# A decoder block on one core: undivided weighted values in self attention, and the half of the rows with which maxima units begin

## The chip, the cores and the metric

The kernel runs on one core of one Trainium2 chip. The metric is device time in microseconds for one execution, from the inputs in device memory to the output there. TensorE (PE in the rows) multiplies into PSUM, 8 banks of 128x512 fp32; its weight loads have rows of their own (PEld). VectorE (DVE), ScalarE (ACT) and GpSimd (POOL) work on SBUF, the first two on PSUM as well. SyncE (SP) issues all transfers of this kernel, in one queue.

## The reference, cut to what matters

```python
def _attend(q, k, v, mask):
    scale = jax.lax.rsqrt(jnp.asarray(D_K, q.dtype))
    logits = jnp.einsum('bhqd,bhkd->bhqk', q, k) * scale
    if mask is not None:
        logits = jnp.where(mask, logits, jnp.asarray(NEG_INF, logits.dtype))
    w = jax.nn.softmax(logits.astype(jnp.float32), axis=-1).astype(q.dtype)
    return jnp.einsum('bhqk,bhkd->bhqd', w, v)

nx = _ln(x, ln1_scale, ln1_bias)
qkv = nx @ W_qkv                       # x: (4, 1024, 256), 16 heads of 16
ctx = _attend(q, k, v, causal)
x = x + heads_together(ctx) @ W_self_out
nx = _ln(x, ln2_scale, ln2_bias)
q = _heads(nx @ W_q, B, L)             # k, v from encoder_output @ W_kv, (4, 154, 256)
x = x + heads_together(_attend(q, k, v, None)) @ W_cross_out
nx = _ln(x, ln3_scale, ln3_bias)
return x + jax.nn.relu(nx @ W1 + b1) @ W2 + b2
```

## The kernel before, in words

Four batches of 1024 tokens go through five stages, one behind the other: A (normalize, queries, keys and values of both attentions), self attention, C (output projection of self attention, residual, normalize, queries of cross attention), cross attention, and E (output projection, residual, feed forward). Each engine has its own list of instructions, written out by hand; semaphores alone tie the lists together. What stands behind a waiting instruction on its engine waits too.

**Self attention** works on 16 units v (4 batches by 4 groups of 4 heads), one per window. The 128 rows of the array are used as two halves of 64: head i of a unit has its keys and queries in half i % 2, and matmuls of different halves can run side by side. A window has 12 steps s. A step is one block of 128 keys against up to 512 queries; steps 0 to 3 are the first half of the queries (512, 384, 256 and 128 wide), steps 4 to 11 the second (five of 512, then 384, 256, 128). Per step TensorE makes four scores (`scores`, L792) in a ring of three banks, ScalarE takes their exponential (`slot`, L1056), GpSimd masks the diagonal blocks (L1521), and two steps later (LAG) TensorE weighs the values with them (`weigh`, L811). The weighing adds into one accumulator bank: for each of the 4 heads 16 weighted values and the sum of the weights. Between the scores stand, at the places `units_at` (place = 5 s + i), 20 units that find the row maxima of the unit v + 2: matmuls of scores without exponential (`max_tile`, L674 and L682) and a maximum on VectorE (L1170). The maxima turn through TensorE (L695) and come back as two more rows of the queries (`rows`).

When the accumulator holds one half of the queries (step 3 or 11), VectorE transposes it in blocks of 32 into oT (`turn_sums`, L1260), which frees the bank, and inverts the sums (`invert`, L1265); GpSimd multiplies (`divide`, L1530); when two units stand side by side in oN, VectorE transposes back (`turn_back`, L1272), and SP stores the context (`store`).

**Stage C** works in halves n of 512 tokens. TensorE transposes the normalized tokens (L643), projects the context of the next batch's half (`project_c`, L845) and makes queries (L648). VectorE adds the residual (L1323), takes moments (L1145, L1150) and normalizes (L1156); GpSimd computes the deviation (`deviation`, L1463 and L1465). The first batch's projection runs in the last two windows of self attention (`ahead_c`). SP stores the sum and loads the next batch's tokens and context (`load_dense`, L524) once the residual is done.

**Cross attention** has 16 windows of 4 steps with 6 maxima units each, through the same functions.

## Time and profile before

| | |
|---|---|
| median of 2 runs | 1042.08 us (1041.97 to 1042.2) |
| the profiled execution | 1036.45 us |
| its span | 1034.6 us |
| TensorE busy, mean granted clock | 983.1 us (95%), 0.981 |
| VectorE, ScalarE, GpSimd busy | 751.6, 646.1, 246.9 us |
| moved by transfers | 123.48 MB |

The span is the time from the first to the last instruction; the execution takes a little longer. A busy share is an average over five stages with different limits. Ends of matmuls are modelled, so that a busy TensorE may wait for a part of that time; its weight loads show more plainly when a semaphore let it go on.

### The profile page before, as it was taken

To read this page: it belongs to the slowest core of one execution; us is meant where nothing else is said; L and a number is where in the kernel's file an instruction comes from. 1 tells how busy PE (TensorE), PEld (TensorE's weight loads), DVE (VectorE), ACT (ScalarE), POOL (GpSimd) and SP (SyncE) were. 2 spreads that over 40 slices of the span, in tenths; PEclk is the share of its full clock that TensorE was granted. 3 is DMA by queue.
4 is the path that set the end of the run, shared out by engine and by line. 5 is a ranking of instruction groups with operands and counts; after the bars stand their busy time and mean duration, and the time that the engine had idled before them with its cause. 6 is when DMAs were issued, how large, how long until landed. Compare 5 with 4: busy or idle time off the path is not lost.

```text
span 1034.6 us, 20032 instructions
## 1 busy us (share of the span) xinstructions
PE 983.1 (95%) x7632; PEld 618.2 (60%) x7632; DVE 751.6 (73%) x1167; ACT 646.1 (62%) x1374; POOL 246.9 (24%) x440
## 2 busy tenths in 40 slices
PE   3899999999999999999999987999999899999998
PEld 2786765555555555555434653544443599999997
DVE  6779779999999999999622774788886545455542
ACT  4453347777777777777776222788887644544443
POOL 6422022222222222222333110011111222222210
PEclk9899999999999999999999998899998999999999
DMA  6798686353535353533325996445453121111111
GB/s 194 238 302 279 187 253 106 63 105 61 109 63 105 64 104 63 107 61 90 134 72 136 299 308 166 100 102 129 104 106 128 41 61 62 49 54 50 34 42 41
DMA packets 78656, 123.48 MB, mean 119 GB/s; under 512 B 11073, under 2 KB 52321, under 8 KB 73569
## 3 DMA queue, kind: packets, MB, share of 16 engines
q1 hardware_dynamic: 78560, 122.21, 45.5%
q8 instruction: 60, 0.98, 0.4%
q14 instruction: 36, 0.29, 0.1%
HBM read 71.96 MB, written 49.17 MB: 117 GB/s over the span
## 4 chain that ended last, share of the span: by engine, by line
PE 84%; DVE 9%; ACT 2%; DMA 2%; issue 1%; SPq 1%; POOL 0%; ACTq 0%; DVEq 0%; POOLq 0%
PE bank L811 19%; PE bank L792 18%; PE bank L674 11%; PE bank L656 9%; PE bank L657 8%; PE bank L658 8%; DVE mx L1170 6%; PE bank L648 3%; PE bank L845 3%; PE bank L682 2%; PE bank L643 2%; ACT probs L1056 1%; DVE nx_mem L1156 1%; DVE probs L1163 1%; DMA k_st<-k_parts 1%
## 5 line engine op out<-in xcount | busy, mean ns | idle before, releaser
L1056 ACT ACTIVATE probs<-bank 128x512 f32<-128x512 f32 (+3 forms) x1024 | 456.6, 521 | 133.3 <-PE bank L792 128.2
L1170 DVE TENSOR_REDUCE mx<-bank 128x2 f32<-128x1024 f32 (+5 forms) x416 | 433.9, 1082 | 49.5 <-PE bank L674 35.9
L792 PE MATMUL bank<-q_st,k_st 64*128 64x512 f32 (+3 forms) x1024 | 297.4, 431 | 10.1 <-ACT probs L1056 8.6
L792 PEld LDWEIGHTS bank<-q_st,k_st 64*128 64x128 f32 x1024 | 139.5, 186 | 196.3 <-ACT probs L1056 179.9
L674 PE MATMUL bank<-k_st,q_st 62*128 62x154 f32 (+4 forms) x1280 | 227.7, 351 | 8.0 <-DVE mx L1170 3.6
L811 PE MATMUL bank<-probs,nx_mem 128*32 128x512 f32 (+3 forms) x2048 | 231.2, 529 | 0.8 <-POOL probs L1521 0.5
L674 PEld LDWEIGHTS bank<-k_st,q_st 62*128 62x128 f32 x1280 | 145.1, 190 | 53.4 <-DVE mx L1170 30.3
L1521 POOL TENSOR_SCALAR_AFFINE_SELECT probs<-probs 128x256 f32<-128x256 f32 x256 | 104.0, 407 | 214.8 <-ACT probs L1056 214.7
L1530 POOL TENSOR_TENSOR oN<-oT,rs 128x256 f32<-128x256 f32 x64 | 41.3, 646 | 224.9 <-DVE rs L1265 224.9
L1102 ACT ACTIVATE hT<-bank,b_sb 128x512 f32<-128x512 f32 x64 | 44.2, 690 | 71.6 <-PE bank L658 71.6
L1412 DVE TENSOR_TENSOR hT_lo<-hT,hT_hi 128x512 fp32r<-128x512 f32 x64 | 42.7, 687 | 58.0 <-ACT hT_hi L1105 57.0
L974 ACT CAST probs<-bank 128x512 fp32r<-128x512 f32 x48 | 28.2, 587 | 87.6 <-PE bank L648 48.5
L682 PE MATMUL bank<-below,eye 64*128 64x64 bf16 (+1 forms) x1024 | 82.4, 208 | 0.0
L1260 DVE STREAM_TRANSPOSE oT<-bank 128x512 f32<-128x512 f32 x64 | 45.7, 714 | 50.2 <-PE bank L811 50.1
L811 PEld LDWEIGHTS bank<-probs,nx_mem 128*32 128x32 f32 x2048 | 42.2, 108 | 57.0 <-issue 38.2
L656 PE MATMUL bank<-nxT_lo,hT_hi 128*128 128x256 f32 x256 | 75.3, 294 | 0.0
L657 PE MATMUL bank<-nxT_hi,hT_lo 128*128 128x256 f32 x256 | 72.4, 283 | 0.0
L658 PE MATMUL bank<-nxT_hi,hT_hi 128*128 128x256 f32 x256 | 72.3, 282 | 0.0
L967 ACT ACTIVATE nxT<-bank,lnb_sb,lns_sb 128x512 f32<-128x512 f32 x48 | 35.0, 779 | 44.3 <-PE bank L643 44.2
L1463 POOL TENSOR_TENSOR veps<-mv,eps_sb 128x4 f32<-128x4 f32 x24 | 8.1, 338 | 224.9 <-DVE mv L1150 224.9
L656 PE MATMUL bank<-nT_lo,w_hi 128*128 128x512 f32 x128 | 50.8, 397 | 2.6 <-DVE nT_lo L1374 2.6
L1163 DVE TENSOR_TENSOR probs<-bank,probs 128x512 fp32r<-128x512 f32 x48 | 32.5, 682 | 27.9 <-ACT probs L974 27.7
(120 smaller groups left out, 1291.5 us busy)
## 6 DMA issues: line engine op xcount, KB each, us to landing
xt<-in_x_dram SPq DMA_DIRECT2D x16, 512.0 KB, 6.4
q_parts<-probs SPq DMA_DIRECT2D x16, 512.0 KB, 5.0
k_parts<-probs SPq DMA_DIRECT2D x16, 512.0 KB, 6.8
q_st<-q_parts SPq DMA_DIRECT2D x32, 256.0 KB, 4.8
k_st<-k_parts SPq DMA_DIRECT2D x32, 256.0 KB, 6.6
qx_parts<-probs SPq DMA_DIRECT2D x16, 512.0 KB, 7.8
q_st<-qx_parts SPq DMA_DIRECT2D x32, 256.0 KB, 5.0
v_aug<-vst_mem SPq DMA_DIRECT2D x8, 544.0 KB, 6.2
```

The source lines that it names most:

```text
L656: pe.matmul(dst, a_hi, b_lo, start=(j == 0), stop=False)
L657: pe.matmul(dst, a_lo, b_hi, start=False, stop=False)
L658: last = pe.matmul(dst, a_hi, b_hi, start=False, stop=(j == len(terms) - 1))
L674: last = pe.matmul(banks[:, j, keys * y:keys * y + keys], q_st[w][h0:h0 + KROWS, i, P * qb:P * qb + P], keys_of(a, v0)[h0:h0 + KROWS, i, k ...
L682: last = pe.matmul(banks[:, j, end - width:end], eye[h0:h0 + HALF, e0:e0 + P], below[h0:h0 + HALF, 0:width], start=False, stop=width == HALF)
L792: pe.matmul(bank[:, m, 0:n], keys_of(a, v0)[rows, i // 2, P * kb:P * kb + P], q_st[w][rows, i // 2, lo:lo + n], start=True, stop=True).the ...
L811: last = pe.matmul(bank[32 * i:32 * i + 32, a.acc[hf % a.AB], lo - HF * hf:lo - HF * hf + n], v_cur[w // 2][:, col:col + 32], probs[:, pt, ...
L1056: act.activation(probs[:, use % NPT, 0:n], bank[:, a.s_banks[use % a.SB], 0:n], ACT.Exp, scale=SCALE).then_inc(a.exp_done, 1)
L1102: act.activation(hT[:, f % HRING, :], bank[:, f % 2, :], ACT.Relu, bias=b1_sb[:, f:f + 1]).then_inc(h_evac, 1)
L1170: dve.tensor_reduce(mx[:, par, part].rearrange("p (j y) -> p j y", j=2)[:, :, blocks.start:blocks[-1] + 1:blocks.step], banks[:, :, 0:len( ...
L1260: dve.transpose(oT[:, hf].rearrange("p c d -> p (c d)"), bank[:, a.acc[hf % a.AB], :]).then_inc(a.acc_free, 1)
L1521: pool.affine_select(out=tri, in_=tri, compare_op=ALU.is_ge, fill=0.0, base=0, pattern=[[0, 2], [1, P]], channel_multiplier=-1).then_inc(a ...
```

## The change

The division of self attention is moved behind the accumulator and behind memory. ScalarE copies the accumulator as it is (`values_out`), each half of the queries at the step behind its last weighing, into a buffer of two units. SP stores the whole unit raw, sums included, and the sums once more by themselves. Once per batch the 16 x 1024 sums are loaded spread over 128 partitions, inverted by VectorE in one instruction (`invert_sums`) and stored. Stage C loads the raw values (`self_raw`) and the reciprocals, each spread over the 16 partitions of its head (`self_inv`), into space of the first weights, and GpSimd multiplies (`scale`) before TensorE projects. The output projection's weights are loaded in 16 pieces in the order that the raw values have. Cross attention keeps the division it had.

The second part: a maxima unit that stands before an odd score begins with the second half of the rows in place of the first.

```diff
+            def load_wso():
+                for k in range(KC):
+                    for g in range(2):
+                        for i in range(4):
+                            row = P * k + 32 * i + DK * g
+                            sp.dma_start(wso_sb[HALF * g + DK * i:HALF * g + DK * i + DK, k, :], w_self_out[row:row + DK]
+                                         ).then_inc(wso_in, 16)
...
+                def store_raw(v):
+                    sp.wait_ge(a.acc_free, 2 + 2 * v + 2)
+                    sp.dma_start(one(self_raw, v).rearrange("u p t -> p (u t)"), o_raw[:, v % 2, :]).then_inc(raw_stored[v % 2], 16)
+                    sp.dma_start(self_sums[v // 4, 4 * (v % 4):4 * (v % 4) + 4], o_raw[DK:P:32, v % 2, :]
+                                 ).then_inc(sums_stored[v % 2], 16)
...
-                    if v0 and v0 % 2 == 0:
+                    if a.causal:
+                        if v0 == 1:
+                            load_wso()
+                        if v0:
+                            store_raw(v0 - 1)
+                        if v0 >= 5 and v0 % 4 == 1:
+                            load_sums(v0 // 4 - 1)
+                        if v0 >= 5 and v0 % 4 == 3:
+                            store_inv(v0 // 4 - 1)
+                    elif v0 and v0 % 2 == 0:
                         store(v0 - 1, b)
...
+            def load_dense(b, hf):
+                load_x(C, x, b, hf)
+                for i in range(2):
+                    sp.wait_ge(raw_stored[i], 16 * 2 * (b + 1))
+                sp.wait_ge(inv_stored, 16 * (b + 1))
+                ts = slice(HF * hf, HF * hf + HF)
+                for k in range(KC):
+                    heads = self_raw[4 * b + 2 * k:4 * b + 2 * k + 2].rearrange("v (i r) t -> (v i) r t", r=32)
+                    sp.dma_start(cT[:, hf, k, :], heads[:, 0:DK, ts]).then_inc(raw_in[hf], 16)
+                for k in range(KC):
+                    heads = self_inv[b, 8 * k:8 * k + 8].unsqueeze(1).to_broadcast([8, DK, L])
+                    sp.dma_start(inv_sb[hf][:, k, :], heads[:, :, ts]).then_inc(raw_in[hf], 16)
...
             for hf in range(2):
                 sums_c(1, hf, True)
                 products_c(0, hf)
-            for hf in range(2):
-                sp.wait_ge(SA.oC_stored[hf], 16 + 16 * 2 * B)
+                if hf == 0:
+                    load_sums(B - 1)
+            store_inv(B - 1)
...
-            def max_tile(a, v0, b, n, ring):
+
+            def max_tile(a, v0, b, n, ring, first=0):
...
+                halves = (first, 1 - first)
...
-                    for j in range(2):
+                    for j in halves:
...
-                                max_tile(a, v0 + 2, b, n, a.MB)
+                                max_tile(a, v0 + 2, b, n, a.MB, i % 2)
...
-                pe.wait_ge(C.x_in[hf], 32 * b + 32)
+                pe.wait_ge(ctx_scaled, n + 1)
...
+                def values_out(q, s):
+                    v1, s1 = divmod(q - LAG, a.NS)
+                    if a.causal and 0 <= v1 < 4 * B and s1 in a.last:
+                        hf = a.last.index(s1)
...
+                        act.wait_ge(a.pv_done, PROBS_STEPS + a.NS * v1 + s1 + 1)
+                        act.copy(o_raw[:, v1 % 2, HF * hf:HF * hf + HF], bank[:, a.acc[hf % a.AB], :]).then_inc(a.acc_free, 1)
...
                     for i in range(4):
+                        if i == a.weigh_at[s] + 1:
+                            values_out(q, s)
...
+            def invert_sums(b):
+                dve.wait_ge(sums_in, 16 * (b + 1))
+                dve.reciprocal(sums_sb[:, b, :], sums_sb[:, b, :]).then_inc(inv_done, 1)
...
+                        if a.causal and n == a.M0 and v0 % 4 == 2 and v0 > 2:
+                            invert_sums(v0 // 4 - 1)
+                        halves = () if a.causal else range(2)
...
                         low(C, 2 * n + c, parts_c[:, hf, c], bank[:, c, :])
                         between(hf, 2 + c)
+                    if n == 0:
+                        invert_sums(B - 1)
...
+            def scale(b, hf):
+                pool.wait_ge(raw_in[hf], 64 * b + 64)
+                pool.tensor_tensor(cT[:, hf], cT[:, hf], inv_sb[hf], ALU.mult).then_inc(ctx_scaled, 1)
...
                     n = 2 * b + hf
                     if more:
+                        scale(b + 1, hf)
                         deviation(C, n + 2, hf)
```

ScalarE's list in self attention, windows 0 and 1 from the first step on. Before, the exponentials stand alone:

```order
L1056 ACTIVATE probs<-bank 128x512 x4
L1056 ACTIVATE probs<-bank 128x384 x4
L1056 ACTIVATE probs<-bank 128x256 x4
L1056 ACTIVATE probs<-bank 128x128 x4
L1056 ACTIVATE probs<-bank 128x512 x20
```

and now:

```order
L1135 ACTIVATE probs<-bank 128x512 x6
L1111 COPY o_mem<-bank 128x512
L1135 ACTIVATE probs<-bank 128x512 x14
L1135 ACTIVATE probs<-bank 128x384 x4
L1135 ACTIVATE probs<-bank 128x256 x4
L1135 ACTIVATE probs<-bank 128x128 x4
L1135 ACTIVATE probs<-bank 128x512 x4
L1135 ACTIVATE probs<-bank 128x384
L1111 COPY o_mem<-bank 128x512
L1135 ACTIVATE probs<-bank 128x384 x3
```

One copy stands in the twenty 512-wide exponentials of steps 4 to 8, behind the sixth; the other in step 1 of the next window, behind its first exponential.

GpSimd's list at the end of self attention and in stage C (L1551 and L1639 clear part of the key stack; vst_mem is the context, wqkv_sb and wkv_sb the reciprocals). Before:

```order
L1521 AFFINE_SELECT probs<-probs 128x2x128 x8
L1530 TENSOR_TENSOR oN<-oT,rs 128x16x16
L1551 MEMSET k_st 128x8x102
L1463 TENSOR_TENSOR veps<-mv,eps_sb 128x4
L1465 TENSOR_TENSOR rstd<-veps,minus_half 128x4
```

and now:

```order
L1609 AFFINE_SELECT probs<-probs 128x2x128 x8
L1639 MEMSET k_st 128x8x102
L1643 TENSOR_TENSOR vst_mem<-vst_mem,wqkv_sb 128x1024
L1552 TENSOR_TENSOR veps<-mv,eps_sb 128x4
L1554 TENSOR_TENSOR rstd<-veps,minus_half 128x4
L1643 TENSOR_TENSOR vst_mem<-vst_mem,wkv_sb 128x1024
```

Each product stands ahead of its own half's deviation and behind the deviation of the half before.

VectorE's list at the start of stage C, with the changed kernel's lines: the residual of batch 1's first half (L1408) and its moments, the low parts of the queries (L1241), and then the last batch's sums:

```order
L1408 TENSOR_TENSOR xn<-xt,bank 128x512 x2
L1223 BN_STATS stats<-xn 128x6 x4
L1228 BN_AGGR mv<-stats 128x2 x4
L1241 TENSOR_TENSOR probs<-bank,probs 128x512 x2
L1334 RECIPROCAL sums_sb<-sums_sb 128x128
L1234 TENSOR_SCALAR nx_mem<-xn,mv,rstd 128x256 x4
```

The reciprocal stands ahead of the normalizing of batch 1's first half and of the residual of its second.

## Rows read from the trace of the kernel before

**Rows 1.** Busy us by stretch: PE, PEld, DVE, ACT, POOL; granted clock, DMA share, GB/s.

```profile
145.00:510.00 365.00, 363.24 (x3605) 188.05 (x3605) 335.31 (x392) 285.18 (x676) 111.30 (x254) 1.00 0.45 91
...
565.30:646.00 80.70, 70.45 (x303) 44.99 (x299) 53.27 (x124) 21.40 (x34) 8.94 (x16) 0.92 0.80 251
```

**Rows 2.** Timeline, the turns (start, length, engine, line, what, [idle before, releaser]).

```profile
249.72 0.09 PEld L695 LDWEIGHTS bank<-ident,mxc 128*32 128x32 f32 x1 [0.24 <-DVE mxc L1175]
...
508.29 0.28 PE L695 MATMUL bank<-ident,mxc 128*32 128x128 f32 x1
```

**Rows 3.** Timeline of weight loads in that window (L792 scores, L811 weighing).

```profile
252.30 0.51 PEld L792 LDWEIGHTS bank<-q_st,k_st 64*128 64x128 f32 x3
252.94 0.16 PEld L811 LDWEIGHTS bank<-probs,nx_mem 128*32 128x32 f32 x8
...
261.10 0.16 PEld L811 LDWEIGHTS bank<-probs,nx_mem 128*32 128x32 f32 x8 [0.24 <-issue]
...
263.28 0.18 PEld L792 LDWEIGHTS bank<-q_st,k_st 64*128 64x128 f32 x1
...
263.71 0.16 PEld L811 LDWEIGHTS bank<-probs,nx_mem 128*32 128x32 f32 x8 [0.25 <-ACT probs L1056]
...
266.31 0.16 PEld L811 LDWEIGHTS bank<-probs,nx_mem 128*32 128x32 f32 x8 [0.24 <-ACT probs L1056]
```

**Rows 4.** Timeline of ScalarE in the same window.

```profile
249.30 3.28 ACT L1056 ACTIVATE probs<-bank 128x512 f32<-128x512 f32 x6
...
258.56 3.54 ACT L1056 ACTIVATE probs<-bank 128x512 f32<-128x512 f32 x7 [0.27 <-PE bank L792]
...
265.24 2.13 ACT L1056 ACTIVATE probs<-bank 128x512 f32<-128x512 f32 x4 [0.54 <-PE bank L792]
```

**Rows 5.** Timeline of VectorE in the same window.

```profile
260.07 0.70 DVE L1260 STREAM_TRANSPOSE oT<-bank 128x512 f32<-128x512 f32 x1
...
263.10 4.75 DVE L1170 TENSOR_REDUCE mx<-bank 128x2 f32<-128x1024 f32 x4 [0.46 <-PE bank L674]
...
270.57 4.62 DVE L1170 TENSOR_REDUCE mx<-bank 128x2 f32<-128x1024 f32 x4 [0.38 <-PE bank L674]
```

**Rows 6.** Timeline of the projection stage: TensorE and GpSimd.

```profile
577.44 3.60 PE L648 MATMUL bank<-nxT,wqx_sb 128*128 128x512 f32 x8
...
581.75 3.62 PE L845 MATMUL bank<-wso_sb,vst_mem 128*128 128x256 f32 x16
585.21 3.60 PE L648 MATMUL bank<-nxT,wqx_sb 128*128 128x512 f32 x8
...
567.15 0.78 POOL L1551 MEMSET k_st<- 128x816 f32 x1
...
580.73 1.01 POOL L1465 TENSOR_TENSOR rstd<-veps,minus_half 128x4 f32<-128x4 f32 x1
```

**Rows 7.** Weight loads at place 23, and the line of the maxima units.

```profile
258.04 0.29 PEld L674 LDWEIGHTS bank<-k_st,q_st 62*128 62x128 f32 x2
...
L674 PEld LDWEIGHTS bank<-k_st,q_st x484: 182/186/189, 222.8 to 481.9; 62*128 62x128 f32 x162
```

**Rows 8.** Timeline of weight loads in cross attention.

```profile
682.15 0.41 PEld L674 LDWEIGHTS bank<-k_st,q_st 62*128 62x128 f32 x6 [0.39 <-DVE mx L1170]
```

**Rows 9.** Two lines of GpSimd (duration ns: min/median/max).

```profile
L1585 POOL TENSOR_TENSOR xt<-xn,b_sb x8: 2371/3294/3298, 812.3 to 1000.1; 128x1024 f32<-128x1024 f32 x8
...
L1469 POOL TENSOR_TENSOR nxT_lo<-nxT,nxT_hi x14: 1274/1286/1292, 26.2 to 119.6; 128x512 fp32r<-128x512 f32 x14
```

**Rows 10.** A stretch (columns as in rows 1) and timeline, late in the projection stage.

```profile
606.70:610.20 3.50, 3.39 (x12) 3.11 (x13) 1.35 (x5) 1.55 (x2) 0.00 (x0) 0.51 1.00 302
...
606.81 1.97 PE L643 MATMUL bank<-ident,nx_mem 128*128 128x128 f32 x8 [1.99 <-DVE mx L1170]
608.57 2.68 PE L845 MATMUL bank<-wso_sb,vst_mem 128*128 128x256 f32 x8
```

**Rows 11.** DMA issues by line (KB each, median us to landing).

```profile
qx_parts<-probs SPq DMA_DIRECT2D x16, 512.0 KB, 7.8
```

More of the change, by code:

```diff
@@ L204, in decoder_block_kernel @@
         c_in = [sem(f"c_in{i}") for i in range(2)]
+        raw_stored, sums_stored = [[sem(f"{n}_stored{i}") for i in range(2)] for n in ("raw", "sums")]
+        sums_in, inv_done, inv_stored = sem("sums_in"), sem("inv_done"), sem("inv_stored")
+        raw_in, ctx_scaled = [sem(f"raw_in{i}") for i in range(2)], sem("ctx_scaled")
+        wso_in = sem("wso_in")
         c_hi, c_lo, nxT_high, nxT_low = sem("c_hi"), sem("c_lo"), sem("nxT_high"), sem("nxT_low")
@@ L502, in window @@
                         load_values(a, v0 + 3, b)
-                    if v0 and v0 % 2 == 0:
+                    if a.causal:
[8 more added lines that the diff above has]
+                    elif v0 and v0 % 2 == 0:
                         store(v0 - 1, b)
-                for hf in range(2):
-                    sp.sem_inc(a.oC_stored[hf], 16)
+                if not a.causal:
+                    for hf in range(2):
+                        sp.sem_inc(a.oC_stored[hf], 16)
                 window(0, 0)
@@ L510, in attention @@
                     window(w, 0)
-                for hf in range(2):
-                    sp.wait_ge(a.oC_stored[hf], 16 + 16 * 2)
+                if not a.causal:
+                    for hf in range(2):
+                        sp.wait_ge(a.oC_stored[hf], 16 + 16 * 2)
                 window(4 * (B - 1) + 1, 0)
@@ L679, in max_tile @@
                         for e0, width in ((HALF, P), (0, HALF)):
-                            for j in range(2):
+                            for j in halves:
                                 h0 = HALF * j
@@ L1135, in _ @@
             dve.sem_inc(h_lo, HRING)
[L1136 to L1139 removed]
+            dve.sem_inc(XA.acc_free, 2)
+            for hf in range(2):
+                dve.sem_inc(XA.oC_ready[hf], 1)
             def moments(ph, src, n, hf):
@@ L1277, in window @@
                             negate(a, v0 + 1, 0, a.MB)
-                        for hf in range(2):
+                        if a.causal and n == a.M0 and v0 % 4 == 2 and v0 > 2:
+                            invert_sums(v0 // 4 - 1)
+                        halves = () if a.causal else range(2)
+                        for hf in halves:
                             v1 = v0 - hf
@@ L1281, in window @@
                                 turn_sums(v1, 0, hf)
-                        for hf in range(2):
+                        for hf in halves:
                             v1 = v0 - hf
@@ L1285, in window @@
                                 invert(v1, 0, hf)
-                        for hf in range(2):
+                        for hf in halves:
                             v1 = v0 - hf
@@ L1296, in slot @@
                         negate(a, v0 + 1, 0, a.MB)
-                    for hf in range(2):
+                    for hf in range(2) if not a.causal else ():
                         v1, s1 = divmod(q - LAG, a.NS)
@@ L1328, in sums_c @@
                 for i in range(2):
-                    residual(C, b, hf, i, 4, 32)
+                    residual(C, b, hf, i, 4, 16)
                 moments(C, xn, 2 * b + hf, hf)
             def ahead_c(step):
+                if step == 1:
+                    invert_sums(B - 2)
                 if step in (9, 17):
@@ L1534, in slot @@
                     v0, s = q // a.NS, q % a.NS
-                    for hf in range(2):
+                    for hf in range(2) if not a.causal else ():
                         v1 = v0 - hf
```

63 lines of the change are left out of this document (39 added, 24 removed).

## The prediction

> **What bounds the kernel now.** I read the stages first. Self attention takes 365 of the 1034.6 us of the span (145 to 510 us), with TensorE, VectorE and ScalarE busy for 363, 335 and 285 us; the projection stage behind it takes 80.7 us and moves 251 GB/s [rows 1]. Busy shares do not say which engine decides, so I went into one window of self attention, the work from one maxima turn to the next. Turns lie at 249.72 and, ten windows on, at 508.29 us, so a window takes 25.86 us [rows 2].
>
> Inside it the weight loads of TensorE and ScalarE's exponentials show a loop [rows 3, 4]. Behind the weighing matmuls of 263.71, which take 1.0 us, scores are issued that reach ScalarE at 265.24. Their exponential takes 0.60 us, which frees one of three score banks, the next score follows, and behind it stands the next weighing, at 266.31. That is 2.60 us; the round before (261.10 to 263.71) took 2.61. ScalarE sits idle 0.54 us in each of them. It is full in one stretch: seven exponentials in 3.54 us from 258.56, each started 0.49 us behind the last.
>
> VectorE looks almost full, but after each operation that the change removes it waits for TensorE: behind the transpose of 260.07 stand two maxima and a reciprocal, then 0.46 us of waiting at 263.10; behind the transpose back stand two maxima, then 0.38 us at 270.57 [rows 5]. Its four maxima from 270.57 do run into the turn, which waits 0.24 us [rows 2, 5]. Nothing removed lies in that run.
>
> The reader should see in the projection stage that TensorE goes without a gap: 7.76 us for each half of 512 tokens (577.44 to 585.21) [rows 6].
>
> **The change, part by part.**
>
> *VectorE's removed work.* In each window two transposes of 0.70 us, two reciprocals of 0.23 and one transpose back of 0.70 leave, 2.6 us. By the waits above I count them 0. If this is wrong it is a gain: at most VectorE's 2.6 us in 14 windows, 36 us.
>
> *ScalarE's added copies.* Each unit of work gets two copies of 128x512 out of PSUM. ScalarE starts 512-wide operations 0.49 us apart [rows 4]. Place one: between the first and the second exponential of step 1. The second one ends at 252.58 now [rows 4], the load of the first score of step 2 follows at 252.63 (the last of three that end at 252.81) and the weighing behind it at 252.94 [rows 3]. All of it moves by 0.48 us, since the next weighing cannot pass. 15 windows have it: +7.2 us. Place two: in the middle of the full stretch, between the second and third exponential of step 5. The score that gates the weighing of 261.10 needs only the exponential before the copy, so it stays; the copy itself now frees the accumulator, at about that time. The three exponentials behind the copy end 0.48 us later, at about 262.8; the fourth score of step 6, at 262.2 now, needs the last of them, and the maxima units queue behind it. They end against the score of 263.28 and the weighing of 263.71 [rows 3]. Of 0.48 us some 0.3 come through: 14 windows, +4.2 us. Bounds of the two together: 0 (both in ScalarE's idle time) and 29 x 0.6 = 17 us. Taken: +11.4.
>
> *The order of halves.* Twelve neighbours in a window used the same half of the rows (six places, at each of which one or two units start in an odd place). Only where the halves had got out of step does it change when they end. I find that in three places. At 258.04 a unit and two scores get in each other's way for some 0.1 us [rows 7]; but what follows waits for ScalarE's full stretch from 258.56 [rows 4]. At the turn TensorE waits for VectorE anyway [rows 2]. In step 5 the next score waits for ScalarE in that same stretch. In self attention: 0. The rows show that loads are mostly hidden: one takes 0.186 us, and at 258.04 two of them, of both halves, are taken in within 0.29 us while a matmul of the first half runs [rows 7]. By the Trainium skill, page "TensorE: Matmul & The Clock Gate", section "The mechanism", a weight load overlaps a running matmul only where the row groups differ; by that rule every same-half neighbour would expose its load, and the sum would be 1043 where by the rows it is 1074. In cross attention two units in a window change; one ends up to 0.1 us earlier and a later one waits 0.39 us for its maxima [rows 8]: -1 us over 14 windows, between -3 and 0.
>
> *The scaling on GpSimd.* Each half of the projection stage now needs a 128x1024 product before TensorE may project. The nearest rows: 128x1024 took 3.29 us (2.37 at least), and 128x512 took 1.29 [rows 9]. Taken 3.0, bounds 2.4 and 3.3. What matters is where it stands: GpSimd does it behind the deviation of the half before. That one ends at 581.74 today, and TensorE starts the next projection at 581.75 [rows 6], so the product lies wholly on the path, with 0.1 us for the semaphore. It closes a loop: projection, residual on VectorE, moments, deviation (580.73), product, projection. The half takes 10.9 us in place of 7.76. Such halves: batch 1's second, batch 2's two, batch 3's first, 4 x 3.1 = +12.4 us. Batch 3's second is covered: TensorE already waits 1.99 us for VectorE there and projects at 608.57 [rows 10], over 3 us behind the deviation. Batch 1's first product stands behind GpSimd's clearing of the key stack (0.78 us at 567.15 now, about 565 then [rows 6]), done at about 568.8 against a projection at 566.3: +2.5.
>
> *The sums' way through memory.* The last batch's sums are stored, loaded, inverted by VectorE and stored again. VectorE's wait stands ahead of normalizing and of the residuals of batch 1's second half. The load is issued behind the loads of batch 2's first half and two stores, at about 578 on the shifted clock; it queues behind some 3 MB, and stores of this stage land 7.8 us after issue [rows 11]. So it lands at 583 to 586 where VectorE is wanted at about 581 for the residual. Taken +3.5, bounds 0 and 7. The reciprocals of 128x128 themselves and the other batches' transfers lie a window ahead: 0.
>
> *TensorE's clock.* In this stage the granted clock is 0.51 from 606.7, its level of 1.2 GHz, right after a wait of 1.99 us, and eight projection matmuls take 2.68 us where sixteen take 3.62 at full clock [rows 6, 10]. A wait of 3.1 us now comes in each half. Each drop costs about 1.7 us (3.4 us at half speed). Taken: two drops, +3; bounds 0 and 9.
>
> *More bytes.* Reciprocals are loaded spread over 16 partitions each, 0.5 MB for a half, three of four batches in the busy stage: 3 MB at 251 GB/s [rows 1] is 12 us of transfers in a stage that grows by 21. Counted 0. On SP the weights of the output projection are 16 small loads in window 1 and the raw values 0.5 MB a window; nobody waits for either.
>
> **Sum:** 11.4 - 1 + 12.4 + 2.5 + 3.5 + 3 = +31.8 us. The profiled execution took 1036.45 us, so 1068.3; the two timed runs have a median of 1042.08, 5.6 above it, which gives **1074 us**. Less and more than 2% (1021 and 1063) is about what a measurement tells from no change.
>
> **Rivals.**
> 1. *The copies hide, the product does not* (0.16). ScalarE's idle 0.54 us in every round speaks for it, the chained exponential at 252.58 against it. Only the projection stage pays: 12.4 + 2.5, less 1, and perhaps the sums: +14 to +18, 1056 to 1060.
> 2. *The projection stage goes badly* (0.12): every half has a clock drop (+9) and the sums' load waits 7 us: 11.4 - 1 + 14.9 + 9 + 7 = +41, and up to 50 with slower transfers: 1083 to 1092.
> 3. *The order of halves frees TensorE* (0.11), the other side. If each same-half neighbour exposes its load, 12 x 0.186 = 2.2 us a window, 31 us over 14 windows, and VectorE, 2.6 us lighter, can follow. Against 18 us in the projection stage that is -13: 1029; it comes under 1021 only where the sums don't wait either and part of VectorE's 2.6 us comes through. It decides where the scores after the odd places start earlier and ScalarE's exponentials with them; the full stretch of 258.56 and the 0.60 us round speak against it.
> 4. *It does not do what it says* in one respect (0.03): the loads of raw values come so late or the product so early that the product is out of the path. Then +5 to +10, 1047 to 1052.
>
> The forecast has 0.58; its own range is 1060 to 1088 with most of it above 1063. Together the range is 1047 to 1090. **Chances:** slower by over 2% 0.66 (0.54 of the forecast and rival 2), same 0.29 (rivals 1 and 4, half of 3 and the forecast's low end), faster 0.05 (the rest of rival 3).
>
> **What would show it.** A window of 26.5 to 26.7 us between turns, the weighing of step 0 3.6 to 3.7 us behind the turn (3.2 now), VectorE's share down but its waits for TensorE up; in the projection stage TensorE waiting for GpSimd some 3 us in each of four halves, one wait of VectorE for the load of the sums, clock drops there. A window at or under 25.8 us would refute the copies' cost, and one near 24 the whole reading of VectorE. The prediction fails if GpSimd's product is much shorter than 2.4 us.

## The result, and the profile after

The changed kernel takes 1082.04 us (median of 11 runs, 1075.04 to 1093.28), the kernel before 1043.92 (10 runs, 1040.93 to 1048.79): a ratio of 1.0355, 95% interval 1.0321 to 1.0389, slower. Ratios leave out executions more than 1.5% above the fastest of the same kernel, and the profiled one of after is among those. The forecast was 1074 us in a range of 1047 to 1090, with slower as the likeliest case at 0.66, so direction and size hold. Its parts hold only for the self attention; in the projection stage the sum came near in part by luck, for a term that costs over 10 us stood in it at 0.

The profiled execution of the kernel after took 1092.08 us, 10 above its median; that of before took 1036.45, 7.5 below the median of the ten. Part of the 55.6 us between them is not the change's: the first turn comes at 113.98 us against 107.28, and over the kernels that follow it comes anywhere between 105.9 and 117.5 with that stage untouched. I therefore compare distances within a trace, stage by stage.

The turns, in the timeline of after (start, length, engine, line, what, [idle before, releaser]); they answer to [rows 2]:

```profile
287.67 0.10 PEld L758 LDWEIGHTS bank<-ident,mxc 128*32 128x32 f32 x1 [0.24 <-DVE mxc L1253]
...
314.21 0.09 PEld L758 LDWEIGHTS bank<-ident,mxc 128*32 128x32 f32 x1 [0.25 <-DVE mxc L1253]
```

A window takes 26.54 us (314.21 less 287.67) where it took 25.86: +0.68, forecast 26.5 to 26.7. From the first to the last turn of self attention it is 412.6 us against 401.0, of which one window with a clock drop holds 2.0. From the last turn to the first turn of cross attention it is 156.3 us against 119.2: **+37.2**. That stretch holds the work of the last two windows, each with its copies still (about 1 us of the 37), and the projection stage. By its projections it falls into three parts: up to batch 1's first 65.3 us against 57.9, from there to the last one 70.2 against 42.3, and behind it 20.9 against 18.9. Sixteen turns of cross attention take 162.2 us against 162.5, and what follows is the same within 0.3 us. So there are two places, about 10 us in the self attention and 37 behind it.

ScalarE in the same window of after, and TensorE's first weighing in it; they answer to [rows 4] and [rows 3]:

```profile
290.05 0.58 ACT L1111 COPY o_mem<-bank 128x512 f32<-128x512 f32 x1
...
298.94 0.62 ACT L1111 COPY o_mem<-bank 128x512 f32<-128x512 f32 x1
299.41 3.79 ACT L1135 ACTIVATE probs<-bank 128x512 f32<-128x512 f32 x7
```

```profile
291.39 0.16 PEld L874 LDWEIGHTS bank<-probs,nx_mem 128*32 128x32 f32 x8
```

The reader should see a copy in each of the two places, each with ScalarE not idle before it and with exponentials right behind it: the next one starts 0.47 us after the copy, twice. The first weighing of a step stands 3.72 us behind the turn (291.39 less 287.67), where it stood 3.22 before [rows 2, 3]: all of the first copy reaches TensorE.

VectorE in the same window, lighter by what left, still waits for TensorE, 0.94 us where it was 0.46 and 0.38 where it was 0.38 (before: [rows 5]):

```profile
301.86 4.64 DVE L1248 TENSOR_REDUCE mx<-bank 128x2 f32<-128x1024 f32 x4 [0.94 <-PE bank L737]
...
309.23 4.62 DVE L1248 TENSOR_REDUCE mx<-bank 128x2 f32<-128x1024 f32 x4 [0.38 <-PE bank L737]
```

The projection stage of after: TensorE's projections (L908), GpSimd's products (L1643) and VectorE's inversion of the last batch's sums (L1334):

```profile
589.37 2.47 POOL L1643 TENSOR_TENSOR vst_mem<-vst_mem,wqkv_sb 128x1024 f32<-128x1024 f32 x1
591.90 3.72 PE L908 MATMUL bank<-wso_sb,vst_mem 128*128 128x256 f32 x16 [1.71 <-POOL vst_mem L1643]
...
599.71 2.34 POOL L1643 TENSOR_TENSOR vst_mem<-vst_mem,wkv_sb 128x1024 f32<-128x1024 f32 x1
602.11 2.21 PE L908 MATMUL bank<-wso_sb,vst_mem 128*128 128x256 f32 x9 [2.18 <-POOL vst_mem L1643]
...
611.56 0.95 DVE L1334 RECIPROCAL sums_sb<-sums_sb 128x128 f32<-128x128 f32 x1 [11.11 <-DMA sums_sb<-self_sums]
...
620.60 4.73 PE L908 MATMUL bank<-wso_sb,vst_mem 128*128 128x256 f32 x11 [5.63 <-POOL vst_mem L1643]
...
632.90 3.72 PE L908 MATMUL bank<-wso_sb,vst_mem 128*128 128x256 f32 x16 [2.18 <-POOL vst_mem L1643]
...
659.68 2.34 POOL L1643 TENSOR_TENSOR vst_mem<-vst_mem,wkv_sb 128x1024 f32<-128x1024 f32 x1 [8.72 <-DMA wkv_sb<-self_inv]
662.07 3.78 PE L908 MATMUL bank<-wso_sb,vst_mem 128*128 128x256 f32 x8 [8.23 <-POOL vst_mem L1643]
```

Read the distances of the projections. Where nothing but GpSimd's loop decides they are 10.2 us (591.90 to 602.11, and 632.90 to 643.11), against 7.76 before [rows 6]; TensorE waits 2.18 us in each, the product's 2.34. Between them lie two long ones: 18.5 us up to 620.60, with VectorE waiting 11.11 us for the sums; and 19.0 us up to 662.07, where the product waits 8.72 us for the reciprocals of batch 3. The one left, up to 632.90, is 12.3 us, part of it with the clock down. The stretches of after (busy us of PE, PEld, DVE, ACT, POOL; granted clock, DMA share, GB/s), answering to the second of [rows 1]:

```profile
585.00:610.00 25.00, 19.54 (x96) 12.14 (x94) 7.84 (x16) 7.84 (x17) 8.71 (x10) 1.00 0.68 185
610.00:630.00 20.00, 10.60 (x35) 7.31 (x36) 13.43 (x32) 2.10 (x4) 4.18 (x5) 0.74 0.59 189
630.00:660.00 30.00, 17.48 (x77) 11.63 (x75) 17.30 (x38) 7.02 (x11) 7.89 (x8) 0.93 0.99 264
660.00:680.00 20.00, 15.07 (x60) 9.21 (x61) 10.31 (x21) 2.73 (x4) 3.23 (x3) 0.76 0.69 208
```

Behind each long wait TensorE's granted clock falls below full speed (0.74 and 0.76), and from 630 to 660 us the DMA share is 0.99. The kernel before had such a stretch too:

```profile
570.00:600.00 30.00, 30.00 (x125) 20.73 (x124) 22.82 (x64) 10.09 (x16) 4.83 (x8) 1.00 0.94 304
```

Its transfers already took 0.94 of the engines' time, yet TensorE went without a gap: they landed early enough.

From batch 1's first projection to the last, in after and in before:

```profile
591.90:662.07 70.17, 43.26 (x166) 28.83 (x166) 35.91 (x85) 12.81 (x20) 17.61 (x15) 0.88 0.79 227
```

```profile
566.23:608.57 42.34, 40.35 (x169) 28.09 (x167) 31.75 (x87) 13.08 (x21) 7.37 (x12) 0.98 0.91 298
```

After moves more bytes there (70.17 us at 227 GB/s are 15.9 MB, 42.34 at 298 are 12.6), but with a lower share: it is not simply full. A short stretch shows one reason. In it the last three of the four loads of one half land (at 605.5, 607.3 and 609.0 us):

```profile
605.00:609.00 4.00, 4.00 (x12) 1.90 (x10) 0.00 (x0) 0.59 (x1) 0.00 (x0) 1.00 0.53 156
```

The share is a mean over 16 DMA engines, and it stands at half: these loads run on 8 of them. Counting the packets under way in the trace gives 8.2 to 8.5 at a time in such stretches, and 17.5 of the 70 us are of this kind (between 7.5 and 9.5 packets, in steps of 0.5 us), 1.0 of the 42 in the kernel before. The semaphore updates say the same: each load of raw values and of reciprocals ends in 9 of them, where each load of the divided values ended in 16. The first kind reads its source as 8 groups of 16 rows, the second as 128 rows; the stores of the sums, 4 rows each, end in 5.

### The profile page after: what moved, and what is told of

Read it like the earlier page. It is cut to its first block, busy times and chain, and to the rows that moved or that the text cites. A ratio compares the mean times of both kernels' runs of the same rounds, so it can differ in the third digit from the quotient of the medians.

```text
span 1090.2 us, 19981 instructions
## 1 busy us (share of the span) xinstructions
PE 1004.0 (92%) x7632; PEld 627.4 (58%) x7632; DVE 726.9 (67%) x1091; ACT 661.3 (61%) x1406; POOL 245.9 (23%) x416
## 4 chain that ended last, share of the span: by engine, by line
PE 79%; DVE 9%; DMA 4%; ACT 4%; POOL 1%; SPq 1%; issue 1%; ACTq 0%; DVEq 0%; POOLq 0%
PE bank L874 18%; PE bank L855 18%; PE bank L737 10%; PE bank L717 9%; PE bank L718 8%; PE bank L719 8%; DVE mx L1248 6%; PE bank L908 3%; ACT probs L1135 2%; PE bank L745 2%; PE bank L709 2%; DMA wkv_sb<-self_inv 2%; DVE nx_mem L1234 1%; PE bank L704 1%; DMA sums_sb<-self_sums 1%
## 5 line engine op out<-in xcount | busy, mean ns | idle before, releaser
L855 PE MATMUL bank<-q_st,k_st 64*128 64x512 f32 (+3 forms) x1024 | 304.5, 435 | 15.1 <-ACT probs L1135 13.5
L855 PEld LDWEIGHTS bank<-q_st,k_st 64*128 64x128 f32 x1024 | 142.7, 187 | 210.0 <-ACT probs L1135 194.1
L737 PE MATMUL bank<-k_st,q_st 62*128 62x154 f32 (+4 forms) x1280 | 230.8, 355 | 11.1 <-DVE mx L1248 6.2
L874 PE MATMUL bank<-probs,nx_mem 128*32 128x512 f32 (+3 forms) x2048 | 233.8, 534 | 0.7 <-POOL probs L1609 0.5
L874 PEld LDWEIGHTS bank<-probs,nx_mem 128*32 128x32 f32 x2048 | 42.3, 109 | 57.0 <-issue 33.9
L908 PE MATMUL bank<-wso_sb,vst_mem 128*128 128x256 f32 x128 | 36.2, 440 | 22.4 <-POOL vst_mem L1643 22.4
L1618 POOL TENSOR_TENSOR o_mem<-o_mem,rs 128x256 f32<-128x256 f32 x32 | 21.5, 673 | 153.6 <-DVE rs L1347 153.6
L1241 DVE TENSOR_TENSOR probs<-bank,probs 128x512 fp32r<-128x512 f32 x48 | 32.4, 682 | 29.1 <-ACT probs L1039 28.8
```

The costliest lines, as they stand in the source:

```text
L737: last = pe.matmul(banks[:, j, keys * y:keys * y + keys], q_st[w][h0:h0 + KROWS, i, P * qb:P * qb + P], keys_of(a, v0)[h0:h0 + KROWS, i, k ...
L855: pe.matmul(bank[:, m, 0:n], keys_of(a, v0)[rows, i // 2, P * kb:P * kb + P], q_st[w][rows, i // 2, lo:lo + n], start=True, stop=True).the ...
L874: last = pe.matmul(bank[32 * i:32 * i + 32, a.acc[hf % a.AB], lo - HF * hf:lo - HF * hf + n], v_cur[w // 2][:, col:col + 32], probs[:, pt, ...
L908: last = pe.matmul(bank[:, 4 + i, D * (t % 2):D * (t % 2) + D], cT[:, hf, k, P * t:P * t + P], wso_sb[:, k, :], start=(k == 0), stop=(k == ...
```

## The experiments

All times are ratios to the kernel before, run on the same chip beside it, with 95% intervals. As the medians scatter by several us, the distance from the last turn of self attention to the first of cross attention ("the stretch", 119.2 us before, 156.3 after) is given from each trace; kernels whose projection stage is that of after showed 151.2 to 161.4, so a difference under 10 us in one trace says little. Much of that scatter lies ahead of batch 1's first projection and goes with the granted clock: 59.0 to 60.0 us where it was 1.00 there, up to 69.4 us where it was 0.85. The time from batch 1's first projection to the last ("the six projections", 42.3 us before, 70.2 after) is steadier, 68.0 to 73.2 in every kernel that keeps all loads of after and 41.9 in the kernel before with the new order, with one exception told below. The cuts of the code are shortened to the lines that matter.

### The parts of the change

**The order of the halves alone**, in the kernel before:

```
-  for j in range(2):
+  for j in (first, 1 - first):   # first = i % 2 for a unit of maxima
```

> The kernel before with the second part of the change alone: maxima units before an odd score begin with the second half of the rows. My theory: same-half neighbours do not expose their weight loads and what follows is held by ScalarE or VectorE, so windows of self attention stay at 25.86 us and the total within 2 us of before (about 1042). Rival (a weight load is exposed at each same-half neighbour): 2.2 us less a window, some 31 us less in all, about 1012. In cross attention 10.1 us a window by both within 0.1.

Measured: 1.0002 (0.9959 to 1.0044). The window is 25.85 us:

```profile
255.34 0.09 PEld L696 LDWEIGHTS bank<-ident,mxc 128*32 128x32 f32 x1 [0.24 <-DVE mxc L1176]
...
281.19 0.10 PEld L696 LDWEIGHTS bank<-ident,mxc 128*32 128x32 f32 x1 [0.24 <-DVE mxc L1176]
```

Cross attention's windows are 10.1 us as before, the stretch 120.1. The order is worth nothing that shows; rival 3 falls.

**The undivided values alone** (the changed kernel with the old order of halves):

```
-  max_tile(a, v0 + 2, b, n, a.MB, i % 2)
+  max_tile(a, v0 + 2, b, n, a.MB)
```

> The changed kernel with the first part alone: every maxima unit begins with the first half again. My theory: the same as the changed kernel, windows of 26.5 us, about 1081. Rival (the order saves time that the copies hide): windows of 26.7 us or more, 3 us or more above the changed kernel.

Measured: 1.0449 (1.0399 to 1.0499), windows 26.54 us, the stretch 157.7: the whole loss comes with this part. The ratio is 0.9 points above that of the full change, and the intervals do not touch; the expectation's rival asked for 3 us or more above, and for wider windows, which are not there. No trace shows an effect of the order: windows and stretch are those of after. So a ratio can be off by a point for reasons that no trace here shows, and I build on no difference of that size alone.

**Both copies on VectorE**, where the transposes stood:

```
-  act.copy(o_raw[:, v1 % 2, HF * hf:HF * hf + HF], bank[:, a.acc[hf % a.AB], :])
+  dve.tensor_copy(o_raw[:, v1 % 2, HF * hf:HF * hf + HF], bank[:, a.acc[hf % a.AB], :])
```

> The changed kernel, but VectorE makes the two copies of the accumulator, at the places where it made its transposes before; ScalarE has exponentials only. My theory (ScalarE's copies lengthen the window by delaying the exponentials behind them): windows go from 26.53 back to 25.86 us, 10 us less in all, about 1072. Rival (it is the raw stores' transfers or SyncE's longer list): windows stay at 26.5. If VectorE's lighter list were worth anything, windows would fall below 25.7.

Measured: 1.0368 (1.0305 to 1.0432), where some 10 us less than the full change were expected: the time does not show the gain, in an interval 13 us wide. In the trace the window is 25.84 us, at the kernel before's:

```profile
259.98 0.09 PEld L758 LDWEIGHTS bank<-ident,mxc 128*32 128x32 f32 x1 [0.25 <-DVE mxc L1253]
...
285.82 0.10 PEld L758 LDWEIGHTS bank<-ident,mxc 128*32 128x32 f32 x1 [0.24 <-DVE mxc L1253]
```

First to last turn takes 403.4 us against 412.6, one window with a clock drop in each. The copies on ScalarE cost the window its 0.68 us. And VectorE, still lighter here by two reciprocals and a transpose back than before, gives nothing: its removed work was worth 0.

**Only the first copy of a unit on VectorE** (place two of the prediction, step 5); the one in step 1 stays on ScalarE:

```
+  if hf == 0: return                       # ScalarE leaves this one out
+  dve.tensor_copy(o_raw[...], bank[...])   # VectorE takes it
```

> The changed kernel with only the first copy of a unit (the one in step 5, place two) on VectorE; the one in step 1 (place one) stays on ScalarE. Measured so far: a window of 25.85 us with both on VectorE, 26.53 with both on ScalarE, so the two cost 0.68 together. By the prediction's terms place one costs 0.48 and place two the rest, 0.20: the window is 26.33 here. Rival: place two carries most of it (the seven exponentials in a row are where ScalarE is full), then the window is 25.9 to 26.1.

Measured: 1.0449 (1.0400 to 1.0498), the window 26.35 us (two of them lie between these turns):

```profile
201.39 0.09 PEld L758 LDWEIGHTS bank<-ident,mxc 128*32 128x32 f32 x1 [0.25 <-DVE mxc L1253]
...
254.09 0.09 PEld L758 LDWEIGHTS bank<-ident,mxc 128*32 128x32 f32 x1 [0.24 <-DVE mxc L1253]
```

So place one costs 0.49 us and place two 0.19 (forecast 0.48 and 0.3), the rival that the full stretch of exponentials carries most of it falls. Its ratio is no better than that of the others; the trace's stretch, 161.4 us, is the longest of all.

### The projection stage

**Products one half ahead** on GpSimd:

```
   if more:
-      scale(b + 1, hf)
+      if n == 0: scale(1, 0)
+      if n + 3 < 2 * B: scale((n + 3) // 2, (n + 3) % 2)
```

> The changed kernel, but in the projection stage GpSimd multiplies one half ahead, before the deviation of the half before. My theory (the product of 2.34 us stands on a closed loop of projection, residual, moments, deviation, product): TensorE's waits of 2.2 us for it go, the half takes 7.8 us where the transfers allow, 7 to 9 us less in all, about 1074. Rival (the stage is held by its transfers): TensorE waits elsewhere as long, 0 to 2 us less.

Measured: 1.0384 (1.0323 to 1.0445), the stretch 159.5. One half closes up (594.7 to 602.5, 7.8 us), the others open: 15.3, 15.2, 12 and 18.2 us. From batch 1's first projection to the last it is 68.5 us against 70.2 in after and 42.3 before. The products now wait 42 us in all for the reciprocals' loads. A miss for the theory that the product's place is what costs.

**The sums early**: fetched right behind the self attention, inverted ahead of the first residual:

```
+  load_sums(B - 1)     # SyncE, behind the last store of the self attention
+  if n == 0: invert_sums(B - 1)   # VectorE, ahead of residual and moments
```

> The changed kernel, but the last batch's sums are fetched right behind the self attention's last store, VectorE inverts them ahead of batch 1's first residual, and SyncE stores them back one half earlier. Theory one (the late sums are a stall of their own): the changed kernel's VectorE stood 11.1 us at the RECIPROCAL, and the half that began there came 18.5 us behind the one before it where the others take 10.2, so that distance falls to 10 to 11 us and the time by 7 to 8 us, to about 1074. Theory two (the transfers hold the stage): VectorE's wait goes, but the next product waits for reciprocals that land as late as before, and the time falls by 0 to 3 us, to 1079 to 1082.

Measured: 1.0381 (1.0307 to 1.0455), the stretch 156.4. The wait shrank but only moved:

```profile
601.09 0.95 DVE L1334 RECIPROCAL sums_sb<-sums_sb 128x128 f32<-128x128 f32 x1 [7.75 <-DMA sums_sb<-self_sums]
...
608.87 6.35 PE L908 MATMUL bank<-wso_sb,vst_mem 128*128 128x256 f32 x16 [8.24 <-POOL vst_mem L1643]
```

The sums can't be loaded before the last values are stored, and that store lands late. Because the inversion stands earlier on VectorE, batch 1's second projection now pays for it, 16.3 us behind the first. Neither theory had this.

**Both edits**:

> The edit on the sums and the products taken one half ahead on GpSimd, together. Theory one (two stalls in a row, each of its own): 8 us from the sums, and from the loop on GpSimd some 2.4 us for each of the halves (1,1) to (3,0) that stood at 10.2 us, together 12 to 16 us less than the changed kernel, about 1067. Theory two (transfers): 0 to 4 us less, 1078 to 1082, with the products waiting for the reciprocals' loads.

Measured: 1.0324 (1.0271 to 1.0378), the stretch 153.1; the products wait 21.9 and 19.6 us for the two buffers of reciprocals. Within the scatter no gain; the six projections take 68.0 us.

**Both edits and the copies on VectorE**:

> The two edits of the kernel before it in this call, and both copies of the weighted values taken on VectorE instead of ScalarE. The window was 25.85 us with the copies there, against 26.53, so 9 us of the self attention come back; whatever the stage behind it gave in the run before stays. Theory one: 1058. Theory two: 1069 to 1073. Neither reaches the kernel before, 1042 us.

Measured: 1.0236 (1.0167 to 1.0306), windows 25.86, the stretch 155.0, the six projections 72.8: nearer to theory two (27 to 31 us above the kernel before) than to theory one (16). This is the best form of the change that I have, and it is slower than the kernel before by some 25 us (17 to 32 by the interval).

**The same without the reciprocals' loads** of batches 1 to 3:

```
-  for k in range(KC):                    # loads of the reciprocals
+  for k in range(KC if b == 0 else 0):
```

> As the kernel with all three edits, but the reciprocals of batches 1 to 3 are not fetched (3 MB of the stage's transfers less; those halves are multiplied with batch 0's reciprocals, so the output is not the reference's). Theory two (transfers hold the stage): 3.1 MB at the 233 to 285 GB/s of the stage after are 11 to 13 us of transfers, and the time falls by 8 to 13 us against the kernel with all three edits. Theory one (the waits for sums and products, not the transfers, made the stage long): with those edits already in, no more than 2 us less.

Measured: 1.0168 (1.0101 to 1.0236). Against the kernel with all three edits that is 7 us less by the ratios, whose intervals overlap, and 11.4 by the medians of the executions that the ratios use (1061.83 against 1073.21). In the traces the stretch is 137.0 us, 18.0 less, and the six projections take 56.4, 16.3 less. What is left waits for other loads:

```profile
587.34 2.34 POOL L1657 TENSOR_TENSOR vst_mem<-vst_mem,wqkv_sb 128x1024 f32<-128x1024 f32 x1 [6.17 <-DMA vst_mem<-self_raw]
...
622.41 2.34 POOL L1657 TENSOR_TENSOR vst_mem<-vst_mem,wkv_sb 128x1024 f32<-128x1024 f32 x1 [11.81 <-DMA vst_mem<-self_raw]
```

**The kernel before with those transfers and nothing else of the change**:

```
+  for k in range(KC):
+      heads = cdram[2 * b + k, 0:8].unsqueeze(1).to_broadcast([8, P // 8, L])
+      sp.dma_start((wqkv_sb, wkv_sb)[hf][:, k, 0:HF], heads[:, :, HF * hf:HF * hf + HF]
+                   ).then_inc(ph.x_in[hf], 16)
```

> The kernel before, with nothing of the change but its extra transfers: for every half of the projection stage two more loads of 0.25 MB, each row spread over 16 partitions as the reciprocals' are (what they bring is not used; TensorE's projection and VectorE's residual wait for them). If the transfers alone hold the stage, it grows by the 10 to 18 us that leaving out 3 MB gave back in the kernel with all three edits: 1052 to 1060. If they only matter together with GpSimd's product and the sums, the loads hide as the prediction had it: no more than 3 us, 1041 to 1046.

Measured: 1.0132 (1.0075 to 1.0189), +13.8 us, the first of the two cases; windows 25.85, the stretch 134.3, +15.1, the six projections 53.2, +10.9. They move 291 GB/s, against 298 in the kernel before: here the longer time goes with the bytes. These loads too end in 9 semaphore updates each. In the timeline TensorE waits where it had no gap:

```profile
600.21 3.72 PE L848 MATMUL bank<-wso_sb,vst_mem 128*128 128x256 f32 x16 [1.54 <-DMA wkv_sb<-self_ctx]
...
613.65 5.91 PE L848 MATMUL bank<-wso_sb,vst_mem 128*128 128x256 f32 x16 [5.41 <-DMA wqkv_sb<-self_ctx]
```

The second takes 5.91 us where sixteen projection matmuls take 3.72 at full clock: the wait is followed by the clock's fall, here too. And SyncE's queue itself slows:

```profile
596.25 2.86 SPq L524 DMA_DIRECT2D vst_mem<-self_ctx  x1
...
608.73 4.74 SPq L524 DMA_DIRECT2D vst_mem<-self_ctx  x1
```

One issue takes 4.74 us where the same line took 0.50 to 1.06 in the kernel before; everything behind it in the queue starts later. This run and the one before it change three things together: the bytes, the issues on SyncE (two a half), and transfers that use 8 engines. Which of them costs the time they do not tell; loads of the same bytes spread over 16 engines were not tried.

**The reciprocals' loads from 128 different rows** (in the kernel with all three edits):

```
-  heads = self_inv[b, 8 * k:8 * k + 8].unsqueeze(1).to_broadcast([8, DK, L])
+  heads = self_raw[4 * b + 2 * k:4 * b + 2 * k + 2]   # b > 0: rows DK to 2 DK of each group of 32
```

> The kernel with all three edits, but the reciprocals' loads of batches 1 to 3 read 128 different rows of the raw values in place of 8 rows 16 times each; bytes, packets and destinations are the same (the halves are multiplied with those values, so the output is not the reference's). If it is the bytes that cost, the time is that of the kernel with all three edits, 1.024 times the kernel before, within 3 us. If it is that sixteen partitions read one row, it gives back 5 to 15 us, towards the 1.017 of the kernel without those loads.

Measured: 1.0330 (1.0269 to 1.0391), neither of the two cases but 0.9 points above the kernel with all three edits; the stretch is 155.6 against 155.0. That looks like no gain, but the trace does not allow the step. Up to batch 1's first projection this execution took 71.9 us against 61.2, at a granted clock of 0.76 against 0.97, and the six projections then took 62.5 us against 72.8, the one value outside the 68.0 to 73.2 of the others. Whether the distinct rows gave those 10 us or the late start did, which lets loads land ahead, stays open. These loads too run on 8 engines (9 updates each).

**The products cut to 64 columns**, all waits and loads kept:

```
-  pool.tensor_tensor(cT[:, hf], cT[:, hf], inv_sb[hf], ALU.mult)
+  pool.tensor_tensor(cT[:, hf, :, 0:32], cT[:, hf, :, 0:32], inv_sb[hf][:, :, 0:32], ALU.mult)
```

> The changed kernel with GpSimd's product cut from 1024 to 64 columns (the rest of the values stays unscaled, so the output is not the reference's); all loads, waits and the order on every queue stay. The predicted term was 12.4 us for four halves of the projection stage and 2.5 for the first of batch 1. If the product's length has that share of its own, the time falls by 10 to 15 us against the changed kernel, to a ratio of about 1.023. If the transfers hold the stage whatever the product takes, it falls by 0 to 5 us, and the halves that stood 10.2 us apart close up while the later ones wait for their loads.

Measured: 1.0394 (1.0275 to 1.0513), the stretch 150.7. Halves do close up, but what they win is waited for again:

```profile
589.90 3.72 PE L908 MATMUL bank<-wso_sb,vst_mem 128*128 128x256 f32 x16 [0.17 <-POOL vst_mem L1643]
605.94 0.95 DVE L1334 RECIPROCAL sums_sb<-sums_sb 128x128 f32<-128x128 f32 x1 [15.68 <-DMA sums_sb<-self_sums]
...
652.24 0.32 POOL L1643 TENSOR_TENSOR vst_mem<-vst_mem,wkv_sb 128x64 f32<-128x64 f32 x1 [7.88 <-DMA wkv_sb<-self_inv]
```

VectorE's wait grew from 11.11 to 15.68 us; from batch 1's first projection to the last it is 70.8 us, against 70.2 in after. Taken away inside the loop, the product's length gives nothing. Ahead of it, from the last turn to batch 1's first projection, it is 59.0 us against 65.3, but most of that goes with the clock (granted 1.00 against 0.92): the runs with the copies on VectorE and without the reciprocals' loads have the full product there, a clock of 1.00, and 60.0 us.

## Why the prediction was right, and where it was not

**VectorE's removed work, 0: right.** The waits of [rows 5] are still there (0.94 and 0.38 us in after), and with the copies on VectorE, still less work than before, the window is 25.84 us.

**The copies, 0.78 us a window: right in mechanism, a little too large.** Measured 0.68: place one 0.49 (0.48 forecast), place two 0.19 (0.3). Reading the chained exponential of [rows 3, 4] gave the first one exactly. The second was a share guessed between 0 and 0.48.

**The order of the halves, 0 and -1: 0 in both.** The kernel with the order alone gives a ratio of 1.0002 and windows of 25.85 us, so the 31 us of rival 3 are not there; the run does not tell apart loads that are hidden from loads that nothing waits for. The 1 us in cross attention does not show either: its windows are 10.1 us before, after and with the order alone. The rule of the Trainium skill, page "TensorE: Matmul & The Clock Gate", section "The mechanism", that a load overlaps a running matmul only where the row groups differ, would have made every same-half neighbour expose its load. The trace of before speaks against it where loads and matmuls use all 128 rows: the sixteen loads of a projection take 3.32 us of the 3.62 that its sixteen matmuls take in all [rows 6].

```profile
581.64 3.32 PEld L845 LDWEIGHTS bank<-wso_sb,vst_mem 128*128 128x128 f32 x16
```

**The product, 12.4 + 2.5 us: mis-sized, and no cost of its own.** The loop is as described (projection, residual, moments, deviation, product) and decides where it is alone: 10.2 us instead of the 10.9 forecast, since the product took 2.34 us and not 3.0; the row that I took it from was the slower case of its kind [rows 9]. That makes 4 x 2.44 = 9.8 us in place of 12.4. But cut the product, and the time between batch 1's first and last projection stays. Of the 2.5 us ahead of batch 1's first projection some 2 may be there: 60.0 us with the product and without copies, at a clock of 1.00, against 57.9 before.

**The sums, +3.5 with bounds of 0 and 7: too small in place, and not separable.** VectorE waited 11.11 us: the load was issued at 601.4 us and landed 10 us later, behind a batch half's loads. Those loads are the ones that run on 8 engines: they end 1.7 to 2.0 us behind one another, the last at 609.0. Moved ahead, its wait was 7.75 us, and the stage as long.

**More bytes, 0: the step that failed.** I divided 3 MB by 251 GB/s, got 12 us, and set them against the 21 us by which the stage would grow, as if transfers could be spread over all of it. They cannot: the load for a half is released by the residual two halves ahead of it, about 15.5 us at the kernel before's pace of 7.76. The kernel before already ran at a DMA share of 0.94 for 30 us. Adding the transfers alone costs 13.8 us (7.8 to 19.7 by the interval), leaving them out of the changed kernel's best form gives back 7 us by the ratios, 11.4 in the medians and 18.0 in its trace. Nor was 251 GB/s the rate of these loads: where they run alone, on half of the engines, the core moves 156 to 171 GB/s (605 to 609 and 625 to 628 us of after), at which 3 MB are 18 to 20 us, an estimate. With a DMA share of 0.94 to 0.99 the traces show 264 GB/s (after), 304 (before) and 339 (before with more loads, 580 to 600 us), so bytes per second do not tell whether the engines are full. The Trainium skill, page "DMA: Bandwidth & Descriptors", section "Specifications", gives some 358 GB/s as the limit of HBM for one core; no stretch quoted here comes up to it.

**Batch 3's second half, "covered": wrong.** Its reciprocals were issued at 642.3 us and landed at about 659.6, the product waited 8.72 us, and the projection came 19.0 us behind the one before it, not about 11.

**The clock, +3: in kind right.** It fell behind each long wait (0.74 and 0.76 in two stretches of 20 us), where the kernel before fell as well, after its one wait [rows 10] (0.77 over 620 to 640 us). From batch 1's first projection to the last it is 0.88 on average against 0.98. Ahead of that it was 0.92 in after and 1.00 in before, which the prediction did not have, and it varies from 0.76 to 1.00 among the kernels that followed. What the change's share of all that is I did not separate.

So the forecast of 31.8 us, of which some 21 behind the self attention, meets 38 to 40 in the medians and, behind the self attention, 37 in the trace. The sign was right by the copies and by a stage in which new waits do sit on the path. That the size is near is partly luck: 14.9 us of it stood on a product whose removal inside the loop gives nothing, and the transfers stood at 0.

The six projections give the steadiest account. They take 42.3 us before, 53.2 with the reciprocals' transfers alone (+10.9), 56.4 with all the rest of the change and the three edits but without those transfers (+14.1), and 72.8 with both, 5.5 over the sum. So the first part, 11 to 16 us, is the reciprocals' transfers. The second, some 14, is the product, the sums and the raw values' loads together: the product was cut and the sums moved, each without a difference, and what waits in the form without the reciprocals' loads waits for the raw values. Why these land later than the divided values did, with as many bytes (eight halves of 0.5 MB), no run settles. The record has two candidates. They run on 8 engines where the divided values' loads ran on 16, and share them with the reciprocals; and they now have to wait for GpSimd ahead of TensorE, so that the same load is wanted earlier. Neither was tried. What is left of the 37 us lies ahead of and behind the six projections, where the clock is lower than before.

## What to carry to other kernels

Ask of every added transfer when it is released and when it is wanted, not how long the stage is: beside a stretch with a DMA share of 0.94, 3 MB more cost 14 us here although no engine of compute was short. Ask too how many DMA engines it uses, since the share is a mean of 16 and can stand at 0.53 with half of them full. Work put on an engine with idle time costs where something chained stands behind it: ScalarE was busy 78% of the self attention, and a copy before a gating exponential still cost its whole 0.49 us. And where several new waits stand in one loop, taking one away can show nothing, as with the product and the sums; add each to the old kernel alone as well, which gave the transfers' price here.

## What the runs showed of the hardware

A 128x1024 product of fp32 on GpSimd took 2.34 to 2.47 us here, against 3.29 for most of the additions of the same shape in the output stage [rows 9], which I did not expect; no run tells why. Loads whose source is read as 8 groups of rows ended in 9 semaphore updates and ran with 8.2 to 8.5 packets under way, loads of 128 rows ended in 16 updates, and with them 14 to 17 packets were under way in most of the kernel before's stage. At a DMA share of 1.00 (606 to 614 us of the kernel before with more loads), a single issue on SyncE's queue took 4.74 us, against 1.06 at most for the same line in the kernel before; in after one load of raw values took 2.93 us to issue, against 0.58 to 1.04 for the other fifteen. The time until the first turn varied from 105.9 to 117.5 us between executions of kernels whose code is the same up to there.
